# Splitting the context's normalisation over three engines and turning the maxima with a transposing DMA

**Trace summary.** How to read it: one execution, slowest core, us unless ns; L and a number is a source line. 1 busy time by engine, 2 the same in 40 slices (tenths; PEclk the granted TensorE clock), 3 DMA queues, 4 the chain that set the end, 5 groups by cost and what they waited for, 6 DMA issues and landing times. The chain is left out here.

```text
span 1935.8 us, 41670 instructions
## 1 busy us (share of the span) xinstructions
PE 1736.3 (90%) x15692; PEld 761.9 (39%) x15692; DVE 1507.4 (78%) x2307; ACT 1407.6 (73%) x2773; POOL 643.1 (33%) x1036
## 2 busy tenths in 40 slices
PE   3889999999999998997486899999999999998994
PEld 2222233223223335897363222232223223237894
DVE  4989998999998973543555899999998999935544
ACT  4479988898898886443335599988988988894441
POOL 4600023143243332574024400131332153243663
PEclk9899999999999999999697799999999999999997
DMA  3332222210011004585103200100100110024676
GB/s 117 135 125 72 81 105 106 91 42 19 19 41 29 9 21 133 186 252 171 67 0 106 75 19 20 34 19 19 35 25 20 34 42 19 3 82 137 211 240 201
DMA packets 82964, 153.05 MB, mean 79 GB/s; under 512 B 19472, under 2 KB 46608, under 8 KB 82768
## 3 DMA queue, kind: packets, MB, share of 16 engines
q1 hardware_dynamic: 73680, 131.67, 21.3%
q0 software_dynamic: 9088, 18.76, 2.7%
HBM read 93.93 MB, written 56.44 MB: 78 GB/s over the span
## 5 line engine op out<-in xcount | busy, mean ns | idle before, releaser
L1021 DVE TENSOR_REDUCE nmax<-ps 128x2 f32<-128x1024 f32 x1024 | 1186.1, 1216 | 107.6 <-PE ps L1593 103.1
L845 ACT ACTIVATE pbuf<-ps 128x512 f32<-128x512 f32 x2048 | 1106.8, 597 | 143.4 <-PE ps L1579 123.9
L1608 PE MATMUL ps<-pbuf,vst 128*32 128x256 f32 x8192 | 656.0, 393 | 20.0 <-ACT ct L822 19.6
L1593 PE MATMUL ps<-ks,qs 48*128 48x512 bf16 x2048 | 399.4, 386 | 31.2 <-DVE nmax L1021 22.0
L1579 PE MATMUL ps<-qs,ks 51*128 51x512 bf16 x2048 | 411.8, 389 | 9.6 <-DMA qs<-nm_scratch 6.9
L1608 PEld LDWEIGHTS ps<-pbuf,vst 128*32 128x32 f32 x8192 | 163.7, 108 | 393.6 <-issue 232.3
L1579 PEld LDWEIGHTS ps<-qs,ks 51*128 51x128 bf16 x2048 | 104.3, 93 | 421.3 <-ACT pbuf L845 357.4
L546 POOL CAST nm<-negm 128x16 bf16<-128x16 f32 x64 | 13.0, 203 | 735.9 <-DVE negm L1029 735.9
L894 ACT ACTIVATE mh<-ps,wt 128x256 f32<-128x256 f32 x312 | 126.1, 470 | 146.1 <-PE ps L1717 146.0
L676 POOL DMA_INDIRECT y_scratch<-ysb,goes x156 | 151.2, 969 | 85.2 <-DVE ysb L1374 49.5
L1717 PE MATMUL ps<-mx,wt 128*128 128x256 f32 x624 | 151.8, 387 | 3.1 <-DVE mx L1356 3.1
(11 more groups left out here) (240 smaller groups left out, 1262.3 us busy)
## 6 DMA issues: line engine op xcount, KB each, us to landing
wt<-in_w SPq DMA_DIRECT2D x78, 578.0 KB
rows_scratch<-wt SPq DMA_DIRECT2D x52, 417.5 KB, 4.5
part_scratch<-qkv SPq DMA_DIRECT2D x32, 384.0 KB, 2.6
ks<-part_scratch SPq DMA_DIRECT2D x384, 32.0 KB
qs<-part_scratch SPq DMA_DIRECT2D x384, 32.0 KB
xt<-rows_scratch SPq DMA_DIRECT2D x78, 130.0 KB
qkv<-y_scratch SPq DMA_DIRECT2D x16, 512.0 KB, 7.1
y_scratch<-ysb,goes POOLq DMA_INDIRECT x156
```

The lines of the kernel that those rows point to most:

```text
L845: act.activation(pbuf[:, step % 3, u, :], ps[:, s_bank(i), :], ACT.Exp, scale=SCALE).then_inc(s_taken, 1)
L1021: dve.tensor_reduce(nmax[:, half, kh, 4 * j + 2 * u:4 * j + 2 * u + 2], ps[:, bank:bank + 2, :], AX.X, ALU.max, negate=True).then_inc(max_ ...
L1593: last = mm(ps[:, bank + hb, :], qs[G % 3][rows, pair, first:first + P], ks[G % 3][rows, pair, kh * 512:kh * 512 + 512], start=True, stop= ...
L1608: last = mm(ps[32 * u:32 * u + 32, PV_BANK, cut], vst[G % 2][:, s % 8, u, :], pbuf[:, (G * 16 + s) % 3, u, cut], start=(s % 8 == 0 and par ...
```

**Old kernel.**

| What | Value |
|---|---|
| Time, median of three runs (lowest, highest) | 1931.2 us (1929.25, 1933.08) |
| Span of the profiled execution | 1935.8 us |
| Busy: PE, VectorE, ScalarE, GpSimd | 90%, 78%, 73%, 33% |
| Exponentials, L845, x2048 | 1106.8 us busy |
| Maxima, L1021, x1024 | 1186.1 us busy, 107.6 us idle before them |
| Reciprocal of the denominators, L1006, x64 | 249 ns each |
| Context product, L1009 (60 to 820 us, x32) | 292 ns each |
| TensorE waiting in its scores for the loaded maxima, L1579 (60 to 820 us) | 6.9 us, once |

**Computes.**

```python
q, k, v = h @ Wq, h @ Wk, h @ Wv                   # 16 heads of width 8
scores = einsum('bqhd,bkhd->bhqk', q, k) / sqrt(8)
attn = softmax(scores)                             # over 1024 keys
ctx = einsum('bhqk,bkhd->bqhd', attn, v)
x = x + ctx @ Wo
...                                                # layer norm, gate, experts
```

**Change tried.** ScalarE copies the 9 columns per head out of PSUM into `heads`, VectorE takes the reciprocals from there, and GpSimd multiplies into `cx`. The `nm` jobs of TensorE and ScalarE go, and the DMA queue of SyncE issues a transposing transfer from `nm` to `nmt` instead, waits for it, and goes on as before. The waits are rewritten accordingly.

```diff
@@ asides
-    if g >= 0:
-        put(3, "nm", g, 1)
-    if g + 1 < GROUPS:
-        put(12, "nm", g + 1, 0)
...
@@ SyncE, stack_max
-                sp.wait_ge(s_taken, S_SLOT[layer, "nm", g, half] + 1)
+                sp.wait_ge(nm_ready, 2 * G + half + 1)
+                sp.dma_start_transpose(nmt[:, half:half + 1, :], nm[:, half, :]).then_inc(nm_turned[half], 16)
+                sp.wait_ge(nm_turned[half], 16 * (G + 1))
...
@@ GpSimd
+            def context(layer, g, half):
+
+                n = ctx_number(layer, g, half)
+                pool.wait_ge(den_ready, n + 1)
...
+                pool.tensor_tensor(dst[:, :, g % 4 * 32:g % 4 * 32 + 32].rearrange("p t (h n) -> p t h n", h=GH),
+                                   heads[:, half, :, :, 0:DH], rd.unsqueeze(3).broadcast_to([P, 4, GH, DH]),
+                                   ALU.mult).then_inc(cx_ready, 1)
...
+                    if g >= 1:
+                        context(layer, g - 1, 1)
...
+                    if g >= 0:
+                        context(layer, g, 0)
...
@@ ScalarE, aside
-                    act.activation(nmt[0:48, half, :], bank.bitcast(BF16)[0:48, 0:P], ACT.Copy).then_inc(s_taken, 1)
...
+            def take_context(layer, g, half):
+
+                n = ctx_number(layer, g, half)
+                i = M_SLOT[layer, "ctx", g, half]
+                if n >= 2:
+                    act.wait_ge(cx_ready, n - 1)
+                act.wait_ge(max_filled, i + 1)
+                act.activation(heads[:, half], ps[:, m_bank(i), :].rearrange("p (t h n) -> p t h n", t=4, h=GH)[
+                    :, :, :, 0:DH + 1], ACT.Copy).then_inc(ctx_taken, 1)
...
+                        if s == 5 and g >= 1:
+                            take_context(layer, g - 1, 1)
+                        if s == 13 and g >= 0:
+                            take_context(layer, g, 0)
...
@@ VectorE
-            def context(layer, g, half):
...
-                chain.link(dve.reciprocal(rd, src[:, :, :, DH]))
...
-                                  src[:, :, :, 0:DH], rd.unsqueeze(3).broadcast_to([P, 4, GH, DH]),
-                                  ALU.mult).then_inc(max_taken, 1)
+            def denominators(layer, g, half):
...
+                dve.reciprocal(rd, heads[:, half, :, :, DH]).then_inc(den_ready, 1)
...
-                        if s == 4 and g >= 1:
-                            context(layer, g - 1, 1)
-                        if s == 12 and g >= 0:
-                            context(layer, g, 0)
+                        if s == 6 and g >= 1:
+                            denominators(layer, g - 1, 1)
+                        if s == 14 and g >= 0:
+                            denominators(layer, g, 0)
...
@@ TensorE, aside
-                    bank = s_slot(layer, *job)
-                    pe.transpose(ps[:, bank, :].bitcast(BF16)[:, 0:P], nm[:, half, :],
-                                 ident_b[:, :]).then_inc(s_filled, 1)
```

More of the change, by code:

```diff
@@ L177, with reduced_slots, ctx_number @@
 S_LAST = [S_SLOT[layer, "s", GROUPS - 1, 15, 3] + 1 for layer in range(2)]
-M_LAST = [M_SLOT[layer, "ctx", GROUPS - 1, 1] + 1 for layer in range(2)]
+def reduced_slots():
+    counts, n = [], 0
+    for key in sorted(M_SLOT, key=M_SLOT.get):
+        n += key[1] == "m"
+        counts.append(n)
+    return counts
+M_COUNT = reduced_slots()
+M_KIND = [key[1] for key in sorted(M_SLOT, key=M_SLOT.get)]
+def ctx_number(layer, g, half):
+    return 2 * (layer * GROUPS + g) + half
 def s_bank(i):
@@ L238, in macaron @@
         cols = part["cols"]
-        ident_b = sb("ident_b", [P, P], BF16)
         st = sb("st", [P, TILES * 6])
@@ L289, in macaron @@
             rden = at_("rden", [P, 2, 16])
+            heads = at_("heads", [P, 2, 4, GH, DH + 1])
         with ExitStack() as phase:
@@ L328, in macaron @@
         small_loaded = sem("small_loaded")
-        consts_done, theta_z, theta_e = sem("consts_done"), sem("theta_z"), sem("theta_e")
+        theta_z, theta_e = sem("theta_z"), sem("theta_e")
         stats_done, var_ready, sd_ready, norm_ready = (sem("stats_done"), sem("var_ready"),
@@ L337, in macaron @@
         max_filled, max_taken = sem("max_filled"), sem("max_taken")
+        ctx_taken, den_ready, cx_ready = sem("ctx_taken"), sem("den_ready"), sem("cx_ready")
         pv_done, ct_ready = sem("pv_done"), sem("ct_ready")
@@ L343, in macaron @@
         nm_stacked = [sem(f"nm_stacked{i}") for i in range(2)]
+        nm_turned = [sem(f"nm_turned{i}") for i in range(2)]
         x2_ready, x_halved, ln_ready, zn2_ready = (sem("x2_ready"), sem("x_halved"), sem("ln_ready"),
@@ L540, in split_max @@
                 pool.wait_ge(neg_ready, 2 * G + half + 1)
-                if g:
-                    pool.wait_ge(s_filled, S_SLOT[layer, "nm", g - 1, half] + 1)
+                if G:
+                    pool.wait_ge(nm_turned[half], 16 * G)
                 col = nm[:, half, 0:48].rearrange("p (h i r t) -> p i h r t", h=2, i=3, r=PAIRS)
@@ L549, in split_max @@
                 pool.tensor_tensor(col[:, 2], r, col[:, 1], ALU.subtract).then_inc(nm_ready, 1)
+            def context(layer, g, half):
+                n = ctx_number(layer, g, half)
+                pool.wait_ge(den_ready, n + 1)
+                tile = (g // 4) * KT + 4 * half
+                dst = cx[:, tile * D:(tile + 4) * D].rearrange("p (t n) -> p t n", t=4)
+                rd = rden[:, half, :].rearrange("p (t h) -> p t h", t=4)
+                pool.tensor_tensor(dst[:, :, g % 4 * 32:g % 4 * 32 + 32].rearrange("p t (h n) -> p t h n", h=GH),
+                                   heads[:, half, :, :, 0:DH], rd.unsqueeze(3).broadcast_to([P, 4, GH, DH]),
+                                   ALU.mult).then_inc(cx_ready, 1)
             def split_chunk(layer, c):
@@ L661, in send @@
                 b = BATCH - 1
+                context(layer, GROUPS - 1, 1)
                 root(layer, LAST - 1)
@@ L794, in aside @@
                                    ACT.Copy).then_inc(s_taken, 1)
-                elif what == "cnt":
+                else:
                     act.activation(counts[:, :], bank[:, 0:EXPERTS], ACT.Copy).then_inc(s_taken, 1)
[L797 to L801, removed]
-                    act.activation(nmt[0:48, half, :], bank.bitcast(BF16)[0:48, 0:P], ACT.Copy).then_inc(s_taken, 1)
             def project(layer):
@@ L847, in attend @@
                 keep_context(layer, GROUPS - 1, 1)
+                take_context(layer, GROUPS - 1, 1)
             def late_aside(layer, job):
@@ L982, in project @@
                     dve.wait_ge(small_loaded, 16)
-                    dve.tensor_copy(ident_b[:, :], ident).then_inc(consts_done, 1)
                 dve.wait_ge(sd_ready, 3 * layer + 1)
@@ L998, in project @@
                         parts(dve, chain, ct[:, :], a, c).then_inc(split_done[a], 1)
-            def context(layer, g, half):
-                i = M_SLOT[layer, "ctx", g, half]
-                dve.wait_ge(max_filled, i + 1)
-                src = ps[:, m_bank(i), :].rearrange("p (t h n) -> p t h n", t=4, h=GH)
-                rd = rden[:, half, :].rearrange("p (t h) -> p t h", t=4)
-                chain.link(dve.reciprocal(rd, src[:, :, :, DH]))
-                tile = (g // 4) * KT + 4 * half
-                dst = cx[:, tile * D:(tile + 4) * D].rearrange("p (t n) -> p t n", t=4)
-                dve.tensor_tensor(dst[:, :, g % 4 * 32:g % 4 * 32 + 32].rearrange("p t (h n) -> p t h n", h=GH),
-                                  src[:, :, :, 0:DH], rd.unsqueeze(3).broadcast_to([P, 4, GH, DH]),
-                                  ALU.mult).then_inc(max_taken, 1)
+            def denominators(layer, g, half):
+                n = ctx_number(layer, g, half)
+                dve.wait_ge(ctx_taken, n + 1)
+                if n >= 2:
+                    dve.wait_ge(cx_ready, n - 1)
+                rd = rden[:, half, :].rearrange("p (t h) -> p t h", t=4)
+                dve.reciprocal(rd, heads[:, half, :, :, DH]).then_inc(den_ready, 1)
             def top(layer, g, s, u):
@@ L1024, in both_halves @@
             def both_halves(layer, g, half):
-                dve.wait_ge(max_taken, M_SLOT[layer, "m", g, 8 * half + 7, 1] + 1)
+                dve.wait_ge(max_taken, M_COUNT[M_SLOT[layer, "m", g, 8 * half + 7, 1]])
                 if layer * GROUPS + g:
@@ L1376, in take_down @@
                     last.then_inc(y_ready, 1)
-                context(layer, GROUPS - 1, 1)
+                denominators(layer, GROUPS - 1, 1)
                 take_turned(0)
@@ L1494, in m_slot @@
                 i = M_SLOT[key]
-                if i >= 2:
-                    pe.wait_ge(max_taken, i - 1)
+                if i >= 2 and M_KIND[i - 2] == "m":
+                    pe.wait_ge(max_taken, M_COUNT[i - 2])
+                elif i >= 2:
+                    pe.wait_ge(ctx_taken, i - 1 - M_COUNT[i - 2])
                 return m_bank(i)
@@ L1521, in aside @@
                     c = job[1]
```

(14 more changed lines are left out.)

**After the run.** Run time went down by 0.78%.

The kernel takes 1915.8 us (median of 4 runs, 1914.9 to 1919.3) against 1932.1 us (4 runs, 1929.3 to 1933.5): a ratio of 0.9922, 95% interval 0.9906 to 0.9939, so it is faster by 0.6 to 0.9%. The prediction was 1913 us, between 1896 and 1934.

What follows compares the result with a forecast made beforehand. The prediction took ScalarE, VectorE and TensorE all as close to full in the attention, ScalarE and TensorE coupled through three score banks. It summed 1931.2 - 30.7 + 10 + 3 = 1913.5 us, predicting 1913 us, between 1896 and 1934.

Steps and rivals of the forecast that it cites:

- The size of the loss, 0.48 us for each transposition: TensorE's attention rounds around a transposition of the maxima: 1.59 us apart where 1.11 is the pace, so 0.48 us lost.
- The reason given for it: In the attention, ScalarE and TensorE hold each other through three score banks; the transposition takes one, losing 0.48 us.
- VectorE needed to lose the product: VectorE's 292 ns context product: removal worth little but needed, since reductions at 1.17 us are the next limit.
- The 10 us that VectorE was to take back: VectorE's reductions, the next limit at 1.17 us each, take back a third of 30.7 us, about 10 us.
- the 30.7 forecast: Gain on the path in the attention: 64 transpositions at 0.48 us each, 30.7 us in all.
- ScalarE's new copy at no cost: ScalarE's copy of 144 context values, much like the dropped 261 ns copy, falls into a 0.61 us wait: priced at nothing.
- GpSimd's product: The context multiplication moved to GpSimd, claimed to be off the path; no time charged.
- The transposing transfer off the path, but for the starts: The maxima's transfer is free within 7.8 us, about 6 us in the other half; about 3 us charged for layer starts.
- The path to the other side: Transfer some 2 us longer than its head start, TensorE waiting in most of 64 halves: about 2040 us; slower, chance 0.13.
- the 3 us charged: Cost of about 3 us for the start of each layer and its longer last context.

**Why the prediction was right, and where its reasons were not.**

The main cause of the gain is that the transposition of the negated maxima left TensorE's order of work. A group's 16 steps fall into two halves, and VectorE's negation of the maxima marks each. The 56 steady halves are those from the fourth mark of a layer to its last, 28 in each layer; a plain half is one without extra jobs. The change shortened the steady halves by 20.5 us in all. With the transposition alone put back into the changed kernel, without a slot of its own in the ring of score banks and without ScalarE's copy, the kernel took 1936.8 us, and the steady halves lost 20.3 of the 20.5 us again.

- **The size of the loss, 0.48 us for each transposition, was near.** It was read from two rounds of TensorE 1.59 us apart where 1.11 is the pace. A plain half, with one transposition in it, fell from 19.34 to 18.94 us, and its neighbours from 19.39 to 18.94, so 0.40 to 0.45 us came through there.
- **The reason given for it was wrong in the main.** The prediction put the loss on the score bank that the transposition took, through which ScalarE and TensorE hold each other. ScalarE's exponentials stayed as large as before, and its idle time ahead of them went down from 143.4 to 90.7 us: it was the one that waited. With ScalarE's copy alone put back the kernel took 1913.8 us and a plain half stayed at 18.93 us; with TensorE's transposition alone put back it was 19.36 us. The cost is at TensorE: from a pair of scores to the pair for the maxima it takes 0.23 us, and 0.69 with the transposition between them, which is itself shown as 0.22. The bank has a smaller part in this: TensorE mostly stood idle for 0.15 us until ScalarE had emptied one, but in six steady halves it was empty already, and the stretch was still 0.59 us. So 0.36 of the 0.46 us lost came without that wait. There the transposition started 0.44 us after the scores, whose pair is shown as 0.39 us, where without it the maxima start after 0.23 us, while the scores are still shown as running. The scores and the maxima run as pairs on 51 and 48 rows of the array, and the transposition stood between them on all 128 rows. The Trainium skill says in "TensorEngine Tiling (Array Packing)", section "Key Properties", that a change of tiling mode drains TensorE; the trace agrees in that the transposition starts 0.05 us after the scores' shown end even where the bank is empty (the profile models that end), but no run here shows that the change of mode is what holds it back.
- **That VectorE needed to lose the product was wrong.** With the transposing transfer alone, the context still on VectorE, the kernel took 1913.5 us (ratio to before 0.9905, interval 0.9888 to 0.9921), no worse than the full change at 0.9922 (0.9906 to 0.9939). The context split alone took 1933.1 us, ratio 1.0005 (0.9990 to 1.0019). Splitting the context's normalisation gave nothing.
- **The 10 us that VectorE was to take back came out near in sum, in part by luck.** With the transposing transfer alone the 56 steady halves gained 20.7 us, where 0.48 us each would be 26.9. Of the 6.2 us missing, some 2.4 are spread over 46 halves, which gained 0.43 us on average (0.40 to 0.47). The other 3.7 or so are missing in ten halves: the second halves of groups with VectorE's gate reductions gained 0.05 us each, and the halves behind them 0.20. That VectorE's reductions set part of the pace there was shown in the changed kernel with reductions over 384 of 512 keys, which cut these two kinds by 0.25 and 0.35 us and the plain half by only 0.12. So some 4 us, and not 10, are missing where VectorE takes its share. Even there it is a share only: the first halves of groups with gate reductions, which the shorter reductions cut by 1.28 us, had gained 0.41 us from the transfer like most others. Another 3.8 us of the 30.7 forecast belong to the other 8 of the 64 transpositions, at the layers' starts and ends, which these halves do not compare. Why the 46 halves gave 0.43 and not 0.48 stays open. The context's split moved time between halves and left the sum at 20.5 us: with it these first halves gained 0.60 us, and those with the statistics of a later norm 0.33 instead of 0.43.
- **ScalarE's new copy at no cost was right.** It takes 0.29 us behind a wait of 0.35 us for TensorE's turned context; with the context split alone a plain half took 19.34 us, as before the change. GpSimd's product, forecast off the path, was so but for a little: TensorE waited for it twice, 2.5 us in all, and twice for VectorE's product before, 1.4 us.
- **The transposing transfer off the path, but for the starts, was right.** It lands 2.3 us after its issue, and the store of the maxima starts 2.3 us after they are ready, where it had started 7.8 us after. The path to the other side, 2 us more than the head start, was far off. At the start of layer 0, where the transfer is exposed, the fourth mark came at 137.6 to 139.6 us in the five kernels with the transfer, and at 135.5 and 135.8 us in the two without: 2 to 4 us, for the 3 us charged. At the start of layer 1 no such cost can be read: from the last mark of layer 0 to the fourth of layer 1 it took 419.2 and 425.5 us in the two kernels without the transfer, 419.4 to 424.3 in the five with it.

Saved in the steady halves 20.5 us, given back at the first start some 2 to 4: that is about 17 us, and the medians show 16.3. The rest is within what the starts vary.

**What to carry to other kernels.**

A small operation that interrupts an engine which sets the pace is priced by the stretch between its neighbours, with it and without it, not by its own duration: here the transposition is shown as 0.22 us and cost 0.46. Where an operation can go to a transfer that has microseconds of head start, move that and time it by itself, for the other half of a joint change may bring nothing. When engines are all near 90% busy, compare stretches of equal work by their marks, kind by kind, because each kind can have another engine that sets its pace.

**What had not been expected of the hardware.**

The transposing transfer of 128 x 128 bf16 values within SBUF: SyncE spends 1.13 us (median) to issue it, where the store behind it takes 0.33 us.
```profile
L432 SPq DMA_TRANSPOSE nmt<-nm x64: 1113/1130/1976, 75.5 to 1686.8; - x64
L436 SPq DMA_DIRECT2D nm_scratch<-nmt x64: 324/333/347, 77.8 to 1689.2; - x64
...
DMA to landing us min/median/max: 2.2/2.3/2.7
```
It lands in 2.2 to 2.7 us, also while other transfers run, and in up to 3.1 us in the kernel with the transfer alone. The packets of the SyncE queue grew from 73680 to 83920, 160 for each of the 64, for 2.1 MB more, and TensorE did not wait for it in the steady halves.
